# A graph network's message stage: a fifth place for copied messages, a moved wait, and early groups stored in pairs

**Profile.** The page is one execution under the profiler, slowest core; times in us unless marked ns, Lnnn a source line. Parts: engine busy times, 40 slices in busy tenths (PEclk is TensorE's granted clock), DMA queues, the critical chain, the costliest instruction groups (busy, mean ns, idle before and its releaser), DMA issues. The chain is left out here.

```text
span 4034.1 us, 85360 instructions
## 1 busy us (share of the span) xinstructions
PE 3102.0 (77%) x19190; PEld 2257.8 (56%) x19191; DVE 2953.6 (73%) x7589; ACT 2234.4 (55%) x6097; POOL 2672.6 (66%) x2650
## 2 busy tenths in 40 slices
PE   7775889999998999999999956666664676667750
PEld 2332444444445777777777735556563566666650
DVE  7799899999996555555555528888887678878758
ACT  1321889898985666666666649989995000000004
POOL 1777777777775777777777730038888777777760
PEclk9998999999999999999999978888887788888875
DMA  8533333333334888888888884457775333323341
GB/s 168 133 100 91 99 105 104 102 96 101 97 97 140 262 262 262 261 262 261 261 261 261 264 230 157 182 196 251 259 249 136 85 79 78 79 73 78 73 47 32
DMA packets 329529, 638.70 MB, mean 158 GB/s; under 512 B 54655, under 2 KB 201384, under 8 KB 323720
## 3 DMA queue, kind: packets, MB, share of 16 engines
q0 software_dynamic: 101888, 246.85, 23.1%
q1 hardware_dynamic: 188728, 268.36, 22.1%
q10 hardware_dynamic: 38736, 121.78, 7.9%
HBM read 424.53 MB, written 212.24 MB: 158 GB/s over the span
## 5 line engine op out<-in xcount | busy, mean ns | idle before, releaser
L356 POOL DMA_INDIRECT rec_d<-arena x830 | 852.4, 1027 | 372.0 <-issue 336.4
L835 POOL DMA_INDIRECT arena<-b_tab,arena x880 | 838.6, 953 | 303.6 <-issue 260.0
L856 DVE TENSOR_TENSOR arena<-psum,arena 128x512 f32<-128x512 f32 x440 | 283.5, 686 | 558.1 <-DMA arena<-b_tab,arena 325.3
L749 PE MATMUL psum<-arena 128*128 128x440 f16 x3360 | 665.6, 350 | 4.4 <-ACT arena L443 3.7
L948 PE MATMUL psum<-weT,arena 128*128 128x256 f32 x1760 | 549.8, 394 | 54.0 <-DVE arena L856 50.6
L443 ACT ACTIVATE arena<-arena 128x128 f16<-128x128 f16 x1680 | 561.9, 386 | 0.4 <-PE psum L749 0.4
L601 DVE TENSOR_SCALAR arena<-iota_t,arena 128x880 f16<-128x880 f16 x840 | 520.4, 664 | 35.3 <-PE psum L749 19.1
L749 PEld LDWEIGHTS psum<-arena 128*128 128x128 f16 x3360 | 316.8, 98 | 350.7 <-DVE arena L601 55.9
L1414 DVE TENSOR_TENSOR arena<-psum,arena 128x258 f32 x880 | 375.3, 426 | 153.2 <-PE psum L1518 146.1
L1518 PE MATMUL psum<-arena,x_sb 128*128 128x129 f32 x2304 | 323.8, 307 | 191.3 <-DVE x_sb L1422 91.7
L951 PE MATMUL psum<-arena 128*128 x2640 | 434.5, 274 | 0.0
(11 more groups left out here) (235 smaller groups left out, 6130.4 us busy)
## 6 DMA issues: line engine op xcount, KB each, us to landing
z_d<-arena ACTq DMA_DIRECT2D x220, 512.0 KB
arena<-z_d SPq DMA_DIRECT2D x44, 2560.0 KB, 9.7
arena<-rec_d SPq DMA_DIRECT2D x220, 260.0 KB
arena<-in_edge_attr SPq DMA_DIRECT2D x83, 640.0 KB
arena<-early_d SPq DMA_DIRECT2D x34, 516.0 KB
arena<-b_tab,arena POOLq DMA_INDIRECT x880
rec_d<-arena POOLq DMA_INDIRECT x831, 2.4
early_d<-arena POOLq DMA_DIRECT2D x18, 516.0 KB, 5.5
```

What stands on the lines that cost most here:

```text
L356: nc.gpsimd.indirect_dma_start(rec_rows, bass.IndirectOffsetOnAxis(e_idx[:, s, k:k + 1], 0), e_buf[:, s, k, :], None).then_inc(s_es[s], 16)
L749: last = nc.tensor.matmul(bank(4 + 2 * k + h)[:, 0:HALF], hot_lane[:, s, k, :], hot_tile[:, s, h * HALF:(h + 1) * HALF], start=start, stop ...
L835: nc.gpsimd.indirect_dma_start(bg[:, s, k, :], None, b_tab, bass.IndirectOffsetOnAxis(rec[:, s, k, H:H + 1].bitcast(I32), 0)).then_inc(s_b ...
```

**Starting point.**

| | before |
|---|---|
| median of 3 runs, us | 4039.43 (4039.12 to 4041.46) |
| the profiled execution's own time, us | 4035.83 |
| its span, us | 4034.1 |
| PE / DVE / ACT / POOL busy | 77% / 73% / 55% / 66% |
| message stage (2407 to 3060 us): DVE waits for ACT L1271, total us | 64.7 |
| same stretch: ACT L1254 waits for PE L1447, total us | 50.2 (50 waits) |
| same stretch: DVE L1333 waits for PE L1461, total us | 16.6 (26 waits) |
| GpSimd waits for the early rows of x1 until | 2677 us |

**Computes.**

```python
# layer 0
z = concat([x[src], x[dst], edge_attr], axis=1) @ W.T + b
z = (z - mean(z, axis=0)) * rsqrt(var(z, axis=0) + 1e-5) * gamma + beta
msg = sigmoid(z[:, :128]) * softplus(z[:, 128:])
agg = zeros_like(x).at[src].add(msg)
x = layernorm(x + (x + agg))
# layer 1
local_mean = segment_sum(x[src], dst) / max(count(dst), 1)
d = tanh(norm(x - local_mean, axis=1))
h = x + 0.2 * (relu(x @ W1 + b1) @ W2 + b2) * d
x = layernorm(x + normalise(h) * gamma1 + beta1)
```

**Change tried.** Four things: the root of the variance no longer waits for the stores of z; SyncE waits for them ahead of its first load of the message stage, and ScalarE after its first sigmoid, ahead of the first write over the place of the stored tiles. `msg` has five places, one for each group of a chunk, and TensorE sums four groups behind its transposes, not three. The early groups are stored to DRAM two at a time, so that a half of the ring (two slots) is stored and waited for as one.

```diff
@@ second stage, ScalarE
                 groups(act, copies, keep, Y_GROUPS, YS, lag=3)
-                for s in range(YS):
-                    act.wait_ge(s_zs[s], (Y_GROUPS // YS) * 16)
                 act.wait_ge(s_fc, 6)
                 nc.scalar.activation(stat[:, 12:14], stat[:, 12:14], ACT.Sqrt).then_inc(s_fin, 1)
...
-        msg = tmp([4, YG * P], F32)
+        msg = tmp([CG, YG * P], F32)
...
+        def ring_half(i):
+            return x_ring if i == 0 else x_ring2
...
-        s_be = [sem(f"early_stored{i}") for i in range(XS)]
+        s_be = [sem(f"early_stored{i}") for i in range(2)]
@@ message stage, SyncE
                 def load(c, j, it):
                     if isinstance(c, int) and c < AHEAD:
                         return
+                    if isinstance(c, int) and c == AHEAD:
+                        for s in range(YS):
+                            sp.wait_ge(s_zs[s], (Y_GROUPS // YS) * 16)
                     wait(sp, s_mt, CG * c - CG * (CS - 1))
...
                 for n in range(EARLY):
-                    sp.wait_ge(s_be[n % XS], (n // XS + 1) * 16)
+                    sp.wait_ge(s_be[n // 2 % 2], (n // 4 + 1) * 16)
@@ GpSimd
-                def keep(g):
-                    pool.wait_ge(s_xe[g % XS], (g // XS + 1) * (16 * G))
-                    pool.dma_start(early_d[:, g, :], ring_slot(g % XS).rearrange("p k f -> p (k f)")).then_inc(s_be[g % XS], 16)
+                def keep(q):
+                    for g in (2 * q, 2 * q + 1):
+                        pool.wait_ge(s_xe[g % XS], (g // XS + 1) * (16 * G))
+                    pool.dma_start(early_d[:, 2 * q:2 * q + 2, :].rearrange("p g c -> p (g c)"),
+                                   ring_half(q % 2).rearrange("p s k f -> p (s k f)")).then_inc(s_be[q % 2], 16)
 
                 for g in range(EARLY):
-                    if g >= XS:
-                        pool.wait_ge(s_be[g % XS], g // XS * 16)
+                    if g >= XS and g % 2 == 0:
+                        pool.wait_ge(s_be[g // 2 % 2], g // XS * 16)
                     for k in range(G):
                         nc.gpsimd.indirect_dma_start(ring_slot(g % XS)[:, k, :], None, x1_tab,
                                                      bass.IndirectOffsetOnAxis(l1_idx[:, g * G + k:g * G + k + 1], 0)).then_inc(s_xe[g % XS], 16)
-                    if g >= 1:
-                        keep(g - 1)
-                keep(EARLY - 1)
-                for i in range(XS):
-                    pool.wait_ge(s_be[i], len(range(i, EARLY, XS)) * 16)
+                    if g >= 2 and g % 2 == 0:
+                        keep(g // 2 - 1)
+                keep(EARLY // 2 - 1)
+                for i in range(2):
+                    pool.wait_ge(s_be[i], len(range(i, EARLY // 2, 2)) * 16)
@@ ScalarE
                         wait(act, s_mt, n + 1)
-                        wait(act, s_sc, n - 3)
-                        nc.scalar.activation(msg[:, r, :], bank(r), ACT.Copy).then_inc(s_mc, 1)
+                        wait(act, s_sc, n - 4)
+                        nc.scalar.activation(msg[:, g, :], bank(r), ACT.Copy).then_inc(s_mc, 1)
...
                         nc.scalar.activation(u, u, ACT.Sigmoid, bias=bn_t[:, 0:1], scale=bn_s[:, 0:1]).then_inc(s_sig, 1)
+                        if first and i == 0:
+                            for s in range(YS):
+                                act.wait_ge(s_zs[s], (Y_GROUPS // YS) * 16)
                         wait(act, s_spl, c + (i - 1))
@@ TensorE, segment
-                        last = nc.tensor.matmul(slots[:, bass.ds(window[k], 1), :].rearrange("p a n -> p (a n)"), hotf[:, g, k, :], msg[:, r, k * P:(k + 1) * P],
+                        last = nc.tensor.matmul(slots[:, bass.ds(window[k], 1), :].rearrange("p a n -> p (a n)"), hotf[:, g, k, :], msg[:, g, k * P:(k + 1) * P],
...
-                LAG = 3
+                LAG = 4
```

**Predicted.** GpSimd's queue was taken to set the end: 34 early groups of gathers, 608 direct gathers, a tail of some 96 us. Hand-over 7, message chunks 6, pairs 15 less 10 gave 18 us, so 4021 us, range 3998 to 4037.

**Outcome.** Change in run time: +1.0%.

The changed kernel takes 4080.03 us (median of 6 runs, 4077.8 to 4088.11) against 4039.8 us for the kernel before on the same chips (6 runs): a ratio of 1.0101, 95% interval 1.0086 to 1.0116. It is 40 us slower, where 18 us faster were forecast. The table is read from the two profiled executions; the first early gather starts at 2674.6 us in the trace of before, not at the 2677 us given in the table of the time before.

What follows compares the result with a forecast made beforehand.

Steps and rivals of the forecast that it cites:

- the price of the longer distance: Message chunks: VectorE's additions wait for one sum more, TensorE needs 1.55 us a group; 6 us counted of up to 20.
- The prediction's own way to a slower kernel: Megabyte stores land late, GpSimd waits some 3 us per pair, chunks lengthen by 0.5 us; about 4050 us, chance of slower 0.09.
- the late stores: Early groups: megabyte stores share DMA engines with loads of z and land late; GpSimd waits some 3 us per pair.
- The gain at ScalarE: Message chunks: order four removes the 1.65 us wait of ScalarE's last copy of a burst for a transpose behind a sum.
- What message chunks save after the early gathers have begun is hidden: Message stage: GpSimd's queue sets the end, so only bringing the early gathers forward or shortening them counts.
- The moved wait: Hand-over: ScalarE's root, computed earlier, releases the next stage about 10 us sooner; the wait returns after the first sigmoid; 7 us.
- The pairs: Early groups' stores: 17 issues fewer give 15 us, against 5 us of waits and 5 us for the larger last store.
- Seventeen stores less: Early groups: 17 store issues fewer, each 0.58 us and a 0.30 us gap, give 15 us.
- The forecast wait for a ring half: Early groups: a half is reused 10 us after its store is issued, a megabyte landed in 9.4 us; about 5 us.

**Why the prediction was wrong.**

**Main cause.** TensorE now sums a group of messages four groups behind its transposes instead of three, so one more of the sums that VectorE adds up stands behind VectorE's own next product, and TensorE does it at its low clock. The changed kernel took 4080.03 us against 4039.8 us before. With only this (and the fifth place for messages) changed, the kernel took 4085.33 us against 4033.1 us before on the same chip; the changed kernel with only the distance put back to three ("distance three" below) took 4022.54 us there. A message chunk grows from 14.6 to 16.4 us, and VectorE's waits for sums from 19.3 to 132.4 us. Filling TensorE's gap ahead of the product with 22 matmuls of zeros per chunk, at distance four, brought the time back to 4030.65 us and 51 of the 78 us that the message stage had lost: two thirds or more of its loss is TensorE's lower clock at the start of each burst. The other 27 us are the order itself and the added matmuls, which in 19 of 43 chunks still ran when the product was ready (42 us in all); no run separates the two.

**The step that failed: the price of the longer distance.** The prediction named the mechanism, VectorE waiting for one sum more, but reckoned with 1.55 us a group, the pace at full clock, and so with a small net gain (6 us of up to 20 over the 19 chunks ahead of the early gathers). The first group after the product took 3.04 us, and in place of the 6 us gained, with this part alone changed, the early gathers began 27.8 us later than before (2702.4 against 2674.6 us). The low pace already stood in the trace of the kernel before, where it fell behind the product in some chunks, as in this one, with 2.73 us for a group and a wait of 0.45 us at VectorE's third add:

```profile
2828.30 0.65 PE L1447 MATMUL psum<-ident,arena 128*128 128x128 f32 x4 [2.49 <-DVE arena L1349]
...
2831.03 1.06 PE L1447 MATMUL psum<-ident,arena 128*128 128x128 f32 x4
2831.38 0.69 DVE L1333 TENSOR_TENSOR arena<-psum,arena 128x512 f32 x1 [0.45 <-PE psum L1461]
```

Before, TensorE's idle time was split in two, 131.6 us for the product and 113.6 us for ScalarE's copies; after, 300.5 us stand ahead of the product, in most chunks 5.96 us, and the granted clock between 2800 and 3060 us fell from 0.88 to 0.78. What follows the product at once is what VectorE is waiting for. The prediction's own way to a slower kernel (about 4050 us) had the same wait, at 0.5 us a chunk, where 1.85 us were measured; the late stores that it added to it did not show.

The Trainium skill, "TensorE: Matmul & The Clock Gate", section "What's actually happening", says of the clock that "the default state is throttled, and activity releases the throttle"; the trace agrees, with 1.11 us for the four transposes after the idle stretch and 0.60 us for the same four later in the burst. By that rule a change of order that only gathers idle time into one place can slow the work behind it, as it did here.

**The gain at ScalarE did not come.** Its last copy of a burst was to be freed of a wait of 1.65 us. Its waits for transposes rose instead, from 61.4 to 106.7 us: in every second chunk ScalarE now reaches its copies while TensorE is still in the burst, and waits for most of the last four transposes, at full clock too: 0.97, 0.95, 0.94 and 0.87 us in the chunk whose burst starts at 2824.88 us.

**"What message chunks save after the early gathers have begun is hidden": true for a saving, and wrongly left at that.** GpSimd's chain did set the end before, but a loss had little room. Before, the stores of x1 were issued from 3094.6 us and took 14 to 21 us to land, some 30 us ahead of GpSimd's first direct gather at 3150.4 us. The message stage then grew by 76 us at its end (VectorE's statistics begin at 3150.2, not 3074.3 us), and GpSimd, done with its early groups, stood idle:

```profile
3193.60 0.98 POOL L1232 DMA_INDIRECT arena<-x_tab,arena  x1 [40.23 <-DMA x_tab<-arena]
```

This wait of 40.2 us is where the loss meets the end: the direct gathers begin 43.2 us later (3193.6 against 3150.4), and the span is 46.5 us longer. It also hid what GpSimd's shorter early part gained: 454.4 us from its first early gather to this wait, against 472.5 us before.

**The moved wait: right in sign, near in size.** 7 us were forecast; no run had it alone. In the changed kernel the second sigmoid of the stage starts at 2407.12 us, against 2411.49 us before, after a new wait for the stores of z:

```profile
2407.12 2.52 ACT L1272 ACTIVATE arena<-arena,stat 128x2560 f32<-128x2560 f32 x1 [6.69 <-DMA z_d<-arena]
```

That is 4.4 us, and 8.6 us (2402.85) in the run with distance three, where the stores landed earlier and VectorE's first product came 8.6 us sooner than before.

**The pairs: right in sign, three terms mis-sized.** The forecast was 15 us less 10 us; at distance three GpSimd's early part is 3.1 us shorter. Seventeen stores less were priced at 0.58 us and a gap of 0.30 us each, 15 us. The gap stands ahead of the next gather with or without a store, so it was counted wrongly: the stores' busy time went from 20.2 to 10.0 us, 10 us saved. Half of that was lost in gathers that took longer, 373.6 us for the 272 early gathers with distance three against 368.5 us before. The forecast wait for a ring half, 5 us, was 1.5 us at most: a megabyte store landed in 5.0 to 5.5 us (median), well inside the 10 us of a group of gathers, and the last wait grew by 1.2 us (3.3 to 4.5), not by 5. No run had the pairs alone. With distance three the early gathers begin 7.7 us sooner and take 468.2 us instead of 472.5 us, which less the longer last wait makes the 10.8 us by which the direct gathers start earlier; the whole kernel is 11 us faster.

**The fifth place.** Before, ScalarE's copies never waited for a sum that the profile shows, so a fifth place had nothing to free at distance three: a chunk takes 14.58 us with four places and 14.62 us with five.

**What to carry to other kernels.**

Before moving work behind a wait, look at who needs its result: a sum that VectorE wants at once should not stand behind the product that VectorE itself makes last. Price what follows TensorE's longest idle stretch at the low clock (the trace of before showed 2.73 us a group where 1.55 us were reckoned), and count how the change gathers or splits that idle time. Where one engine's chain hides another's, write down the slack: a gain in the hidden chain is worth nothing, and a loss counts in full once the slack is used up (here 76 us of loss, some 30 us of slack, and 43 us by which the direct gathers began later).

**What the runs showed of the hardware.**

Adding work made a kernel faster: 22 matmuls of 512 columns per chunk in an idle stretch raised the granted clock from 0.78 to 0.96 and took the ratio to the kernel before from 1.0101 to 1.0000. Where VectorE hardly waited for TensorE (22.7 us in the whole stage), ten such matmuls per chunk changed nothing that could be measured. Twenty-two also came late in 19 of 43 chunks, so a filler of this kind should end before the awaited result is there.

GpSimd's gathers take long where they meet VectorE's large elementwise operations. In the changed kernel with the distance put back to three:

```profile
2715.36 2.83 DVE L1355 SCALAR_TENSOR_TENSOR arena<-arena 128x2560 f32<-128x2560 f32 x1 [2.09 <-ACT arena L1280]
2715.76 3.24 POOL L1222 DMA_INDIRECT x_sb<-x_tab,l_idx  x1 [0.30 <-issue]
2718.28 2.83 DVE L1358 TENSOR_TENSOR arena<-arena 128x2560 f32<-128x2560 f32 x1
2719.31 2.63 POOL L1222 DMA_INDIRECT x_sb<-x_tab,l_idx  x1 [0.30 <-issue]
...
2722.24 0.95 POOL L1222 DMA_INDIRECT x_sb<-x_tab,l_idx  x1 [0.30 <-issue]
```

Both gathers end 0.8 us after the operation that overlaps them (2719.00 after 2718.19, 2721.94 after 2721.11), and the next takes 0.95 us again. Between 2690 and 3040 us this run has 50 gathers of more than 1.2 us among 197. All but one of them start while such an operation runs and end 0.81 to 0.83 us after it; 16 gathers that start ahead of one, by up to 0.92 us, take 0.95 us as ever. The kernel before has 49 long ones among 198, the changed kernel, with fewer chunks in that time, 42 among 206. The Trainium skill, "SBUF — State Buffer", section "SBUF: two separate sides", has a port pair that the two engines share under an exclusive lock, held for a whole instruction, and counts among its takers a VectorE operation with two SBUF inputs, against a GpSimd operation that reads SBUF. Both operations here have two SBUF inputs, and the long gathers fit such a lock, but no run took VectorE's operations away, so the cause is not shown. That the early gathers with pairs became 5 us longer may come from more or longer holds of this kind; no run isolated it.
